# LayerNorm rows of a retention and routed-attention block transposed by DMA in place of TensorE

## What was changed

The 16 transposes of `hi` in `ln1` and the 32 of `hi` and `lo` in `prep`, per batch element, leave TensorE, and their copies out of PSUM leave ScalarE. SyncE issues a DMA transpose of each whole 128x1024 tile straight into `xnT` or `xlT`, in its program between the loads and stores that it already had. In `ln1` the transpose of a tile stands ahead of the load that follows it. In `prep` the two transposes of a tile follow the store of its new rows. The waits for TensorE's transposes (`tp`) and for ScalarE's copies (`tpe`) become waits on four semaphores that the transposes count up.

```diff
@@ -247,6 +247,11 @@
                     sy.wait_ge(s["yo1"], 16 * 8 * b)
                 for i in range(32):
                     n = b * 32 + i
+                    if 3 <= i < 16:
+                        transpose(sy, b * 48 + i - 3, hi[(i - 3) % 2], s["nrm"], n - 2)
+                    if i == 16:
+                        for t in range(13, 16):
+                            transpose(sy, b * 48 + t, hi[t % 2], s["nrm"], b * 32 + t + 1)
                     if i >= 16:
 
                         if i == 16:
@@ -259,8 +264,10 @@
                         s[f"xl{n % 3}"], 16)
                     if i >= 18:
                         store_x1(sy, b, i - 18)
-                store_x1(sy, b, 14)
-                store_x1(sy, b, 15)
+                        rows_out(sy, b, i - 18)
+                for t in range(14, 16):
+                    store_x1(sy, b, t)
+                    rows_out(sy, b, t)
                 for k in range(3):
                     sy.wait_ge(s[f"xst{k}"], 16 * xst_total(b, k))
                 for t in range(NT):
@@ -282,6 +289,34 @@
 
         def xst_total(b, k):
             return sum(1 for m in range((b + 1) * 32) if m % 32 >= 16 and m % 3 == k)
+
+        def transpose(sy, m, src, sem, value):
+            sy.wait_ge(sem, value)
+            t = m % 48 if m % 48 < 16 else (m % 48 - 16) // 2
+            if m % 48 >= 16 and m % 2:
+                out = xlT[t % 2].ap().rearrange("p (a t) -> p a t", a=NCT)
+            else:
+                out = xn4[:, :, t * 128:(t + 1) * 128]
+            sy.dma_start_transpose(out=out, in_=src[:, :]).then_inc(s[f"tpd{tpd_slot(m)[0]}"], 16)
+
+        def rows_out(sy, b, t):
+            m = b * 48 + 16 + 2 * t
+            if t >= 2:
+                sy.wait_ge(s["lgm"], b * 16 + t - 1)
+            transpose(sy, m, hi[t % 2], s["hic"], b * 16 + t + 1)
+            transpose(sy, m + 1, lo[t % 2], s["lo"], b * 16 + t + 1)
+
+        def tpd_slot(m):
+
+            b, i = m // 48, m % 48
+            if i < 16:
+                return i % 2, b * 16 + i // 2 + 1
+            t = (i - 16) // 2
+            return (2 + t % 2, b * 8 + t // 2 + 1) if i % 2 else (t % 2, b * 16 + 8 + t // 2 + 1)
+
+        def tpd_wait(eng, m):
+            k, count = tpd_slot(m)
+            eng.wait_ge(s[f"tpd{k}"], 16 * count)
 
         def store_x1(sy, b, t):
             n = b * 32 + 16 + t
@@ -354,7 +389,7 @@
                         x_plus_bias(t + 1)
                     g.wait_ge(s["hic"], b * 16 + t + 1)
                     if t >= 2:
-                        g.wait_ge(s["tp"], b * 48 + 16 + 2 * (t - 2) + 2)
+                        tpd_wait(g, b * 48 + 16 + 2 * (t - 2) + 1)
                     g.tensor_tensor(out=lo[t % 2][:, :], in0=tmp[t % 2][:, :], in1=hi[t % 2][:, :],
                                     op=OP.subtract).then_inc(s["lo"], 1)
                 for i in range(4, 12):
@@ -391,14 +426,6 @@
                 count[0] += 1
                 holder[k] = (reader, count[0])
                 return PJ[k]
-
-            def transposes(m, src):
-                if m >= 2:
-                    te.wait_ge(s["tpe"], m - 1)
-                for a in range(NCT):
-                    tr = te.transpose(TPB[:, (m % 2) * 1024 + a * 128:(m % 2) * 1024 + (a + 1) * 128],
-                                      src[:, a * 128:(a + 1) * 128], identb[:, :])
-                tr.then_inc(s["tp"], 1)
 
             def qkv(b, p):
                 q = b * NP + p
@@ -497,7 +524,8 @@
             def prep(b):
                 def logits(t):
                     m = b * 48 + 16 + 2 * t
-                    te.wait_ge(s["tpe"], m + 2)
+                    tpd_wait(te, m)
+                    tpd_wait(te, m + 1)
                     te.wait_ge(s["lge"], b * 4 + t // 4)
                     c0 = (t % 4) * 80
                     for a in range(NCT):
@@ -509,11 +537,6 @@
                     mm.then_inc(s["lgm"], 1)
 
                 for t in range(NT):
-                    m = b * 48 + 16 + 2 * t
-                    te.wait_ge(s["hic"], b * 16 + t + 1)
-                    transposes(m, hi[t % 2])
-                    te.wait_ge(s["lo"], b * 16 + t + 1)
-                    transposes(m + 1, lo[t % 2])
                     if t % 4:
                         logits(t - 1)
                     if t % 4 == 3:
@@ -628,10 +651,8 @@
                 project(NT - 1)
 
             for b in range(NB):
-                for t in range(NT):
-                    te.wait_ge(s["nrm"], b * 32 + t + 1)
-                    transposes(b * 48 + t, hi[t % 2])
-                te.wait_ge(s["tpe"], b * 48 + 16)
+                tpd_wait(te, b * 48 + 14)
+                tpd_wait(te, b * 48 + 15)
                 for _ in qkv(b, 0):
                     pass
                 for p in range(NP):
@@ -680,7 +701,7 @@
                         load_stats(t + 1)
                     v.wait_ge(s["rstd"], n + 1)
                     if t >= 2:
-                        v.wait_ge(s["tp"], b * 48 + t - 1)
+                        tpd_wait(v, b * 48 + t - 2)
                     v.tensor_scalar(out=hi[t % 2][:, :], in0=xs[n % 3][:, :], scalar1=mv[:, 2 * t:2 * t + 1],
                                     scalar2=rstd[:, t:t + 1], op0=OP.subtract, op1=OP.mult).then_inc(s["nrm"], 1)
 
@@ -957,18 +978,11 @@
                 sc.wait_ge(s["lnl"], n + 1)
                 sc.activation(out=rstd[:, t:t + 1], in_=lnv[:, t:t + 1], func=AF.Exp, scale=-0.5).then_inc(s["rstd"], 1)
 
-            def evict_hi(m, t):
-                sc.wait_ge(s["tp"], m + 1)
-                sc.copy(out=xn4[:, :, t * 128:(t + 1) * 128],
-                        in_=TPB[:, (m % 2) * 1024:(m % 2 + 1) * 1024].rearrange("p (a t) -> p a t", a=NCT)).then_inc(
-                            s["tpe"], 1)
-
             def ln1(b):
                 inverse_std(b * 32, 0)
                 for t in range(NT):
                     if t + 1 < NT:
                         inverse_std(b * 32 + t + 1, t + 1)
-                    evict_hi(b * 48 + t, t)
 
             def qkv(b, p):
                 for kind in range(2):
@@ -1017,14 +1031,6 @@
                 sc.activation(out=gnc[:, 8:9], in_=gnc[:, 7:8], func=AF.Exp, scale=-0.5).then_inc(s["gna"], 1)
 
             def prep(b):
-                def evict(t):
-                    m = b * 48 + 16 + 2 * t
-                    evict_hi(m, t)
-                    sc.wait_ge(s["tp"], m + 2)
-                    if t >= 2:
-                        sc.wait_ge(s["lgm"], b * 16 + t - 1)
-                    sc.copy(out=xlT[t % 2][:, :], in_=TPB[:, 1024:2048]).then_inc(s["tpe"], 1)
-
                 inverse_std(b * 32 + 16, 0)
                 for t in range(NT):
                     n = b * 32 + 16 + t
@@ -1032,12 +1038,8 @@
                         inverse_std(n + 1, t + 1)
                     sc.wait_ge(s["nrm"], n + 1)
                     if t >= 2:
-                        sc.wait_ge(s["tp"], b * 48 + 16 + 2 * (t - 2) + 1)
+                        tpd_wait(sc, b * 48 + 16 + 2 * (t - 2))
                     sc.copy(out=hi[t % 2][:, :], in_=tmp[t % 2][:, :]).then_inc(s["hic"], 1)
-                    if t % 4:
-                        evict(t - 1)
-                    if t % 4 == 3:
-                        evict(t)
                     yield
 
             def gates(b):
```

More of the change, by code:

```diff
@@ L26 @@
 SEMS = (
-    "const", "pkvz", "pkvd", "pkv", "whl", "xl0", "xl1", "xl2", "bs", "lst", "lnl", "rstd", "nrm", "tp", "tpe",
+    "const", "pkvz", "pkvd", "pkv", "whl", "xl0", "xl1", "xl2", "bs", "lst", "lnl", "rstd", "nrm", "tpd0", "tpd1", "tpd2", "tpd3",
     "wB0", "wB1", "pj", "pa", "pe", "qg", "kt", "kd", "st", "sm", "um", "rec", "mbz", "mb", "ro", "re", "rs",
```

## The computation

```python
# x: (16, 2048, 1024) float32
h  = layernorm(x)                            # no weight, no bias
q, k, v = split(h @ W_qkv)                   # 16 heads of 64
r  = (q @ k.T * decay) @ v + (q @ past_kv) * 1024
x  = x + group_norm(r)                       # statistics over the whole batch element
h  = layernorm(x)
ss, sd = sigmoid(h @ Ws), sigmoid(h @ Wd)    # 8 heads x 5 experts each
ms, md = top3_mask(ss), top3_mask(sd)
q  = einsum('bthed,bthe->bhtd', h @ Wq, sd * md)
k, v = (the same of h @ Wkv with ss * ms)
out = softmax(q @ k.T / 8) @ v               # full attention over 2048 rows
x  = x + einsum('bthem,bthe->btm', out @ Wo, md)
```

## The kernel as it stood

| what | value |
|---|---|
| time, median of 3 runs | 2832.77 us (2819.08 to 2929.82) |
| the profiled execution's own time | 2824.35 us |
| its span on the slowest core | 2822.7 us (2789.7 to 2822.7 over the cores) |
| TensorE busy | 2129.0 us, 75% |
| VectorE busy | 1179.4 us, 42% |
| ScalarE busy | 1047.9 us, 37% |
| GpSimd busy | 288.4 us, 10% |
| DMA, all queues | 134.24 MB, mean 48 GB/s |
| chain that ended last, by engine | PE 64%, DVE 14%, ACT 8%, issue 5%, DMA 5%, POOL 3% |

### Its profile

One profiled execution on the slowest core, in us unless ns is written; L12 is line 12 of the kernel. 1 busy time (PEld: TensorE's weight loads), 2 busy tenths in 40 slices (PEclk: granted clock), 3 DMA queues, 4 the chain that ended last, 5 costly groups with the idle time before them and its releaser, 6 DMA issues.

```text
span 2822.7 us, 54331 instructions; the slowest of 8 cores (2789.7 to 2822.7 us)
## 1 busy us (share of the span) xinstructions
PE 2129.0 (75%) x21092; PEld 1425.3 (50%) x21092; DVE 1179.4 (42%) x2157; ACT 1047.9 (37%) x1733; POOL 288.4 (10%) x212
## 2 busy tenths in 40 slices
PE   1889535558999999966629894356589999999666
PEld 1556424436666666634315563334366666666333
DVE  3455654344333333314454566444443333333244
ACT  2323212212555555554223332212225555555541
POOL 1132131210000000000002221311100000000000
PEclk9999767779999999957659996677799999999577
DMA  7273021204111200002261821211031112000022
GB/s 156 38 99 35 33 73 45 60 31 67 25 20 20 27 14 2 1 15 90 92 167 15 109 24 46 75 45 46 30 72 20 20 20 39 2 2 1 26 95 105
DMA packets 102075, 134.24 MB, mean 48 GB/s; under 512 B 56066, under 2 KB 80772, under 8 KB 101700
## 3 DMA queue, kind: packets, MB, share of 16 engines
q0 software_dynamic: 76304, 44.83, 12.8%
q1 hardware_dynamic: 25524, 85.93, 9.2%
HBM read 142.02 MB, written 33.55 MB: 62 GB/s over the span
## 4 chain that ended last, share of the span: by engine, by line
PE 64%; DVE 14%; ACT 8%; issue 5%; DMA 5%; POOL 3%; DVEq 0%; SPq 0%; ACTq 0%; POOLq 0%
PE PJ L537 29%; PE S L586 7%; ACT P L1099 6%; PE PJ L411 6%; PE U L595 5%; PE PJ L421 4%; PE RB L621 3%; PE RB L551 2%; PE PJ L609 2%; POOL lo L358 2%; DMA xs<-x 2%; DVE st L663 2%; DVE Mf L737 2%; DVE tmp L782 2%; DVE xs L788 2%
## 5 line engine op out<-in xcount | busy, mean ns | idle before, releaser
L537 PE MATMUL PJ<-wF,xnT 128*128 128x320 bf16 x6144 | 949.9, 303 | 13.1 <-DVE prod L855 13.1
L1099 ACT ACTIVATE P<-S,bias 128x512 bf16<-128x512 f32 x1024 | 648.3, 684 | 576.9 <-PE S L586 565.1
L855 DVE TENSOR_TENSOR prod<-PJ,gatesf 128x320 bf16<-128x320 f32 x768 | 377.1, 492 | 968.7 <-PE PJ L537 967.5
L537 PEld LDWEIGHTS PJ<-wF,xnT 128*128 128x128 bf16 x6144 | 574.4, 99 | 222.3 <-issue 20.1
L399 PE MATMUL TPB<-identb,hi 128*128 128x128 bf16 x512 | 64.7, 306 | 427.9 <-ACT xnT L962 181.8
L586 PE MATMUL S<-qT,kT 64*128 64x512 bf16 x1024 | 219.2, 412 | 145.0 <-ACT P L1099 133.1
L399 PEld LDWEIGHTS TPB<-identb,hi 128*128 128x128 bf16 x512 | 49.5, 138 | 440.6 <-issue 440.6
L411 PE MATMUL PJ<-xnT,wB 128*128 128x512 bf16 x1024 | 243.2, 388 | 14.5 <-DMA wB<-Wqkv 11.7
L595 PEld LDWEIGHTS U<-va,P 128*128 128x128 bf16 x4096 | 164.1, 101 | 132.9 <-issue 132.9
L595 PE MATMUL U<-va,P 128*128 128x65 bf16 x4096 | 228.6, 202 | 0.0
L586 PEld LDWEIGHTS S<-qT,kT 64*128 64x128 bf16 x1024 | 56.0, 93 | 238.2 <-issue 223.3
(11 more groups left out here) (103 smaller groups left out, 2172.5 us busy)
## 6 DMA issues: line engine op xcount, KB each, us to landing
xs<-x SPq DMA_DIRECT2D x64, 512.0 KB, 4.0
wF<-Wkv POOLq DMA_DIRECT2D x16, 1280.0 KB, 13.6
x1d<-xs SPq DMA_DIRECT2D x32, 512.0 KB, 4.9
x1s<-x1d SPq DMA_DIRECT2D x32, 512.0 KB, 3.8
y<-x1s SPq DMA_DIRECT2D x32, 512.0 KB, 2.7
wB<-Wqkv POOLq DMA_DIRECT2D x48, 256.0 KB, 7.5
wF<-Wq POOLq DMA_DIRECT2D x8, 1280.0 KB, 16.0
dmask<-c_dmask SPq DMA_DIRECT2D x1, 1024.0 KB
```

The costliest lines, as they stand in the source:

```text
L537: mm = te.matmul(ps[:, 0:320], xnT[:, a * T + t * 128:a * T + (t + 1) * 128], wF[i % 4][:, a * 640 + hh * 320:a * 640 + (hh + 1) * 320], s ...
L855: v.tensor_tensor(out=prod[k % 4].ap().rearrange("p (e j) -> p e j", e=EF)[:, :, hh * 64:hh * 64 + 64], in0=PJ[(n_pj[0] - 1) % 3][:, 0:320 ...
L1099: sc.activation(out=P[e % 4][hh][:, :], in_=SP_[hh][:, :], func=AF.Exp, bias=bias[:, 2 * (p % 2) + hh:2 * (p % 2) + hh + 1], scale=0.125). ...
```

## Timing with the edit

The kernel now needs 3.9% less time.

| | before | after |
|---|---|---|
| median of all runs, us | 2819.75 | 2759.51 |
| mean of the runs that the ratio compares, us | 2821.0 (5 runs) | 2710.6 (3 runs) |
| ratio after to before, 95% interval | | 0.9609 (0.9574 to 0.9643) |
| span of core 5 in the profile, us | 2822.7 | 2703.7 |
| its mean granted clock | 0.859 | 0.879 |

What follows compares the result with a forecast made beforehand. It took the second LayerNorm as bound by a per-tile engine round trip, the first as paced by loads. 2833 - 126 (second) + 44 (first, net) = 2750 us; it predicted 2755 us, range 2670 to 2900.

Steps and rivals of the forecast that it cites:

- The woven stretch: Second LayerNorm with first gated projection: three tiles in four overlap VectorE's next normalization; four tiles 85 to 64 us, 126 less.
- The round trip: Second LayerNorm, one tile: VectorE's start to its next, 19.4 us, said to pass through five engines.
- the length of a group before: Four tiles of the second LayerNorm before the change: 85 us, between gate calculations starting at 571.29 and 656.20.
- The first LayerNorm: 16 tiles per batch: the transpose precedes the load in the same queue, delaying it 2 to 4 us; 48 us more.
- TensorE's tail: End of the first LayerNorm: some 4 us of TensorE's work saved, set against 48 us more.
- 3 us for each of eight pairs of tiles: First LayerNorm: load delay per pair of tiles, 8 pairs x 3 us x 2 batches = 48 us more.
- The landing of a transpose: DMA transpose of 256 KB: estimated 4 us, from 512 KB stores at 4.9 us and loads at 4.0.
- The way to slower: Both LayerNorm stretches queue-bound if each transpose occupies the queue for 10 us: 3340 us; slower given 0.26.

## Afterwards

### Why the prediction was right, and which terms were mis-sized

**The cause.** The kernel became 3.9% faster (ratio 0.9609) because TensorE, which runs in program order, no longer waits, in three of four woven steps, for the tile that VectorE has just normalized: a step took 19.4 us before and 10.4 after. With all the transposes kept on TensorE and their copies on ScalarE, and both only taken one tile later, the kernel took 2694.34 us (ratio 0.9548); with the DMA transposes kept and TensorE made to wait for the same tile's, it took 2934.73 us (ratio 1.0399). The first frees no engine and gains at least as much as the change; the second frees as much as the change and is slower than before. Of the 142.8 us that the six woven groups lost, 131.4 came with the order alone; DMA in place of TensorE and ScalarE accounts for the last 11 or 12. The waits before had two orders behind them, TensorE's and that of ScalarE's copies behind the next `hi`; no run moved one without the other, but the wait put back on TensorE alone undid the gain.

**The woven stretch: mechanism right, size 17 us short.** The prediction said that three tiles in four would overlap VectorE's next normalization with the projection, at about 11 us a tile and 64 us for four. The trace has 20.8 us for two tiles and 64.1 for four. (The round trip runs through four engines, VectorE, ScalarE, GpSimd and TensorE, not five as the prediction counted.) The saving was forecast as 126 us and measured as 142.8. The term that was off is the length of a group before: 85 us was read from the last of the three groups in one element (571.29 to 656.20), and the mean of all six was 87.9. Six times 2.9 us is the difference.

**The first LayerNorm: mechanism right, loss overstated, tail wrong.** The transposes were to delay the loads behind them in SyncE's queue by 48 us, and TensorE's tail to give 4 back; measured were 29.5 us lost by the stage's ends, and 31 by the run that put only this stage back on TensorE and ScalarE (2683.09 us, ratio 0.95). The term was 3 us for each of eight pairs of tiles. In the first element seven pairs from 39.06 to 82.33 became seven from 36.80 to 96.20: 6.18 us to 8.49, which is 2.3 each. It splits into 1.2 us of issue on SyncE ahead of the load and about 1 us of later landing; the second element lost only 12.4 us in all. The tail gave nothing back: from the last normalization to the first projection lay 4.6 us before (82.33 to 86.91) and 5.6 after (96.20 to 101.83), because the last transpose's issue and landing took longer than TensorE's transposes and ScalarE's copy; in the second element it was 3.6 and 5.7.

**The landing of a transpose.** It was put at 4 us from 512 KB loads and stores, as an estimate; the median was 3.1 us. The way to slower, 10 us in the queue for each, did not come about: SyncE's queue carried two transposes, a load and a store in a 10.4 us step.

Both mis-sized stretches erred the same way. The sum 2833 - 126 + 44 gives 2751 us (it was written as 2750, and 2755 was named without a term for the rest), so a ratio of 0.9725 (2755 to 2833) was forecast and 0.9609 measured. That 2755 lies so near the 2759.51 of the table is chance.

### What to carry to other kernels

When one engine feeds a chain that returns to it (TensorE to VectorE to ScalarE to GpSimd to TensorE), look first at what its program order makes it wait for: taking the fed-back work one tile later gave here 4.5% with no work moved to another engine. A move to another engine can carry such a reordering with it, as here, so run the reordering by itself before crediting the move. Then look, stage by stage, at whether the destination sets the pace there: the same DMA transposes gained 12 us in `prep` and lost about 30 in the first LayerNorm, whose pace the loads in the same queue set.

### What the runs showed of the hardware that was not expected

**What a DMA transpose costs its queue.** SyncE was busy 1.22 us issuing one 128x1024 bf16 transpose, against about 0.5 for a 512 KB load. Timeline of SyncE's queue in one step of the run that kept the DMA transposes and made TensorE wait for the same tile's:

```profile
477.39 1.22 SPq L300 DMA_TRANSPOSE xlT<-lo  x1
478.76 0.46 SPq L263 DMA_DIRECT2D xs<-x  x1
```

The hardware queue, before and after (packets, MB, and the time that the packets took as a share of 16 engines' span):

```profile
q1 hardware_dynamic: 25524, 85.93, 9.2%
```

```profile
q1 hardware_dynamic: 126900, 111.11, 15.3%
```

The 96 transposes added 101,376 packets, 1,056 each, and 25.18 MB, 262 kB each. How fast one moves shows in the same run, at a moment when nothing else is in flight beside it. The first row is of a transpose alone, the second of the load and the store that follow the two transposes (busy us and count by engine, granted clock, DMA share, GB/s):

```profile
579.00:579.40 0.40, 0.00 (x0) 0.00 (x0) 0.00 (x0) 0.00 (x0) 0.40 (x1) 0.50 1.12 217
...
585.00:586.00 1.00, 1.00 (x7) 0.54 (x5) 0.00 (x0) 0.00 (x0) 0.00 (x0) 0.50 1.03 422
```

With the DMA engines as busy in both, the transpose moved 217 GB/s and the plain transfers 422.
The Trainium skill, "Advanced Engine Details and Errata", section "X-Bar Transpose (TRN2)", expects 350 to 400 GB/s and a transpose as fast as a plain transfer; these rows disagree, with about half of that for the transpose.

**The wait also halved TensorE's clock.** Stretches of the kernel before: TensorE standing, then its transposes and logits (columns as above):

```profile
529.70:537.60 7.90, 0.00 (x0) 0.00 (x0) 5.24 (x7) 2.55 (x5) 0.81 (x1) 0.65 0.12 20
537.60:541.50 3.90, 3.34 (x39) 3.14 (x40) 0.00 (x0) 0.81 (x1) 3.62 (x2) 0.50 0.71 232
```

The logits of the changed kernel, after 2.2 us without work:

```profile
503.80:506.00 2.20, 0.01 (x1) 0.00 (x0) 1.98 (x3) 0.00 (x0) 0.99 (x1) 1.00 1.17 197
506.00:506.90 0.90, 0.85 (x24) 0.88 (x25) 0.85 (x1) 0.00 (x0) 0.00 (x0) 1.00 0.67 150
```

Over the 7.9 us without a matmul the granted clock averaged 0.65, and it stood at 0.50, 1.2 GHz, through the transposes and logits of the kernel before; the 24 logit products took 1.6 us there and 0.85 at 1.00, 2.4 GHz, after. The changed kernel is not free of it: in the step of a group's last tile, which waits for its own rows, the first product took 3.82 us at 463.99 (granted clock 0.62 from 463.90 to 468.30) against 2.17 at 507.07. Over the woven groups of the first element the mean granted clock rose only from 0.74 (401 to 656) to 0.80 (417 to 603). What share of the 142.8 us is due to the clock was not measured apart.
The Trainium skill, "TensorE: Matmul & The Clock Gate", section "What's actually happening", says that the idle engine is throttled to half rate and activity releases it; the first two rows agree.
